# Gated cross-attention and mixture of experts on one core: the opening laid out anew, and y copied one expert earlier

## The chip, the core and the metric

One core of a Trainium2 chip runs the kernel. The metric is the device time of one execution in microseconds (us). The engines are TensorE (PE), VectorE (DVE), ScalarE (ACT), GpSimd (POOL) and SyncE (SP), which issues most transfers.

## What is computed

Each of 32 sequences has 128 positions, so there are 4096 tokens of width 128; each position reads the matrix of its own index (`itok`), and the same for all sequences.

```python
def _L0_xattn_ref(x, layer_idx, weight):
    w = weight[layer_idx]
    return jnp.einsum('bsd,sod->bso', x, w)
...
    shared = jax.nn.relu(xt @ sW1 + sb1) @ sW2 + sb2
    logits = xt @ router_W + router_b
    probs = jax.nn.softmax(logits / T, axis=-1)
    top_p, top_i = jax.lax.top_k(probs, K)
    cw = cw.at[jnp.arange(n)[:, None], top_i].set(top_p)
    h = jax.nn.relu(jnp.einsum('nd,edh->neh', xt, eW1) + eb1)
    ye = jnp.einsum('neh,ehd->ned', h, eW2) + eb2
    routed = jnp.einsum('ned,ne->nd', ye, cw)
...
x = x + jnp.tanh(g_xattn[0]) * _L0_xattn_ref(_layernorm(x, axis=-1), itok_S_0_31, ctx_1024)
x = x + jnp.tanh(g_ffn[0]) * _L0_ffn_ref(_layernorm(x, axis=-1), ...)
```

There are 15 experts, 3 kept for each token, and one shared expert; all hidden widths are 128.

## The kernel before

The tokens are cut into 8 chunks of 16 positions, 512 tokens each (`NCHUNK`, `TOK`). Every chunk takes 16 steps `u`: step 0 is the shared expert, step `u` is expert `u - 1`. All engines run the same two loops over chunk `c` and step `u` (from L640 on PE, L814 on ACT, L1124 on DVE, L397 on POOL), each a queue in order, tied by semaphores.

A step is this. PE multiplies the tokens by the first weights into one of four z banks: `first(c, u)`, three matmuls of 512 columns (L533 to L535), since float32 is made of a rounded high part and a low part of each operand. DVE takes the maximum with minus the bias and multiplies by the expert's gate: `scale(c, u)`, L1038 (L1027 for step 0). ACT rounds the result to its high part: `hi_t`, L766. POOL subtracts for the low part: `low`, L383. Five steps later (`LAG`) PE multiplies by the second weights and adds into `y_bank`: `second`, L559 to L561. What the biases contribute comes by one more matmul, `finish_y` (L577), after the last `second` of the chunk. Then ACT copies `y_bank` out (`copy_y`, L751), and the next chunk's `second` of step 0 waits for `y_copied` (L552), as it overwrites the bank. There are eight slots of t, so PE may run ahead of DVE by the four z banks: `first` waits for `t_ready` of four steps back.

Beside the steps, each chunk's preparation runs during the chunks before it, at steps that the tables L40 to L50 give: layer norm, transposing, the product with the matrices of its positions (`cross`), second norm, router (`router`, `shift_logits`, `exps`, `probabilities`, `top_three`, `gates`), and the transposed gates. SP writes the gates to DRAM and reads them back broadcast to all partitions, four transfers per chunk (`GROUP`, `spread_gates`); the last group waits until the last `scale` of the chunk before. SP also gathers the matrices of the next chunk's positions with 16 copies (`gather`, L240).

The opening is written by hand (L612 to L638 on PE, L787 to L812 on ACT, L1078 to L1122 on DVE). PE transposes the 32 matrices (L416) as they land, ACT and DVE copy them out (L774, L881), the first chunk's cross product reads them at addresses from registers (L443), and its norm (L906), transposing (L470), router (L499, L501) and first five experts follow. Then come 16 products of one column for the bias term (`offsets`, L602), the transposed gates (L513), and the gates of experts 0 to 5 by PE instead of DRAM: a matmul with a selector (`spread_directly`, L571) and a copy by ACT (L758), in turns through one bank.

## Time and profile before

| | us |
|---|---|
| median of 3 runs | 281.28 (281.08 to 283.76) |
| the profiled execution | 282.3 |
| its span, first to last instruction | 280.3 |
| PE busy | 241.8 (86%) |
| POOL busy | 190.2 (68%) |
| DVE busy | 185.2 (66%) |
| ACT busy | 132.2 (47%) |
| granted TensorE clock, mean | 0.949 |

The page says how busy each engine was over the whole span. The forty slices say when; one slice is 7 us. The timeline gives single instructions with the idle time before them and what ended it. PE's durations overlap: matmuls of 512 columns that start every 0.23 us are listed at 0.40 us each.

### The profile page before, as it was taken

How to read it: one execution, taken by the hardware profiler on the slowest of the kernel's cores; microseconds unless marked ns; L12 is line 12 of the kernel's file. 1: busy time of each engine (PE TensorE's matmuls, PEld its weight loads, DVE VectorE, ACT ScalarE, POOL GpSimd, SP SyncE). 2: the span in 40 equal slices, each digit the busy share in tenths (PEclk: the TensorE clock that was granted, in tenths of full speed). 3: DMA queues.
4: the chain of work that ended last, by engine and by line, in shares of the span. 5: the costliest groups of instructions: out<-in, count | busy, mean ns of one | idle time of the engine just before them, and what ended most of it. 6: DMA issues, size and time to landing. Idle time of an engine off the chain costs nothing.

```text
span 280.3 us, 4658 instructions
## 1 busy us (share of the span) xinstructions
PE 241.8 (86%) x1297; PEld 191.2 (68%) x1297; DVE 185.2 (66%) x526; ACT 132.2 (47%) x250; POOL 190.2 (68%) x183
## 2 busy tenths in 40 slices
PE   0873995978977998799979997999799989997993
PEld 0862882766856786678767885788578868885881
DVE  4466717885487877478768777777867586644561
ACT  2323216752475358335662467246734653534430
POOL 5124712975697578658986798679957986869830
PEclk9996667699999999799999999999999999999999
DMA  5994308643596039901793189217901490167011
GB/s 128 289 276 110 99 8 277 211 118 101 150 373 206 0 80 354 314 10 42 257 351 109 42 265 361 89 37 256 375 14 29 170 407 1 44 256 305 1 37 37
DMA packets 29386, 46.19 MB, mean 165 GB/s; under 512 B 4249, under 2 KB 22970, under 8 KB 26418
## 3 DMA queue, kind: packets, MB, share of 16 engines
q1 hardware_dynamic: 28592, 45.76, 50.6%
q10 hardware_dynamic: 770, 0.15, 0.3%
q8 instruction: 10, 0.16, 0.2%
q14 instruction: 14, 0.11, 0.1%
HBM read 36.21 MB, written 2.34 MB: 138 GB/s over the span
## 4 chain that ended last, share of the span: by engine, by line
PE 63%; POOL 10%; issue 8%; DVE 7%; DMA 5%; ACT 3%; SPq 1%; DVEq 0%; POOLq 0%; ACTq 0%
PE y_bank L559 9%; PE z L533 9%; PE y_bank L560 8%; PE y_bank L561 8%; PE z L535 8%; PE z L534 8%; POOL t_lo L383 7%; PE att_bank L460 2%; DMA gates_all<-gates_scratch 2%; PE z L416 2%; DMA gates_all<-in_ctx 2%; PE small_bank L602 2%; ACT y_sb L751 1%; DVE logits L968 1%; PE small_bank L499 1%
## 5 line engine op out<-in xcount | busy, mean ns | idle before, releaser
L383 POOL TENSOR_TENSOR t_lo<-t_all,t_hi 128x512 fp32r<-128x512 f32 x125 | 159.7, 1292 | 60.8 <-ACT t_hi L766 58.9
L1038 DVE SCALAR_TENSOR_TENSOR t_all<-z,neg_b1T,gates_all 128x512 f32<-128x512 f32 x120 | 88.6, 744 | 54.1 <-PE z L535 33.7
L766 ACT ACTIVATE t_hi<-t_all 128x512 fp32r<-128x512 f32 x128 | 79.3, 628 | 71.2 <-DVE t_all L1038 68.8
L559 PE MATMUL y_bank<-t_hi,w_hi 128*128 128x512 f32 x128 | 52.5, 410 | 9.6 <-ACT y_sb L751 9.6
L533 PE MATMUL z<-x_hi,w_hi 128*128 128x512 f32 x127 | 55.3, 435 | 0.0
L560 PE MATMUL y_bank<-t_hi,w_lo 128*128 128x512 f32 x128 | 51.4, 401 | 0.0
L535 PE MATMUL z<-x_hi,w_lo 128*128 128x512 f32 x127 | 51.4, 404 | 0.0
L534 PE MATMUL z<-x_lo,w_hi 128*128 128x512 f32 x127 | 51.2, 403 | 0.0
L561 PE MATMUL y_bank<-t_lo,w_hi 128*128 128x512 f32 x128 | 51.1, 399 | 0.0
L559 PEld LDWEIGHTS y_bank<-t_hi,w_hi 128*128 128x128 f32 x128 | 24.5, 192 | 17.8 <-ACT y_sb L751 12.6
L535 PEld LDWEIGHTS z<-x_hi,w_lo 128*128 128x128 f32 x127 | 24.7, 194 | 6.1
L533 PEld LDWEIGHTS z<-x_hi,w_hi 128*128 128x128 f32 x127 | 24.9, 196 | 5.6 <-issue 1.4
L561 PEld LDWEIGHTS y_bank<-t_lo,w_hi 128*128 128x128 f32 x128 | 24.5, 191 | 6.0
L560 PEld LDWEIGHTS y_bank<-t_hi,w_lo 128*128 128x128 f32 x128 | 24.6, 192 | 5.4
L534 PEld LDWEIGHTS z<-x_lo,w_hi 128*128 128x128 f32 x127 | 24.9, 196 | 4.1
L699 ACT ACTIVATE xn<-x_sb,shift,rstd 128x128 f32<-128x128 f32 x28 | 12.2, 484 | 9.2 <-DVE shift L940 9.2
L687 ACT ACTIVATE xn<-x_sb,shift,rstd 128x128 f32<-128x128 f32 x24 | 10.5, 483 | 9.3 <-DVE shift L864 9.3
L416 PE MATMUL z<-ident,gates_all 128*128 128x128 f32 x32 | 6.3, 365 | 7.9 <-DMA gates_all<-in_ctx 7.9
L864 DVE SCALAR_TENSOR_TENSOR shift<-mean_var,rstd 128x4 f32<-128x4 f32 x6 | 7.5, 1256 | 6.8 <-POOL rstd L347 6.8
L940 DVE SCALAR_TENSOR_TENSOR shift<-mean_var,rstd 128x4 f32<-128x4 f32 x7 | 8.2, 1167 | 5.5 <-POOL rstd L364 5.5
L416 PEld LDWEIGHTS z<-ident,gates_all 128*128 128x128 f32 x32 | 5.3, 194 | 8.4 <-issue 7.8
L345 POOL TENSOR_SCALAR var_eps<-mean_var 128x4 f32<-128x4 f32 x8 | 1.8, 230 | 11.3 <-DVE mean_var L859 11.3
(138 smaller groups left out, 274.3 us busy)
## 6 DMA issues: line engine op xcount, KB each, us to landing
gates_all<-gates_scratch SPq DMA_DIRECT2D x15, 1024.0 KB, 6.8
gates_all<-gates_scratch SPq DMA_DIRECT2D x8, 1280.0 KB, 8.1
ctx_of_pos<-ctxT SPq DMA_DIRECT2D x112, 64.0 KB, 4.7
gates_all<-gates_scratch SPq DMA_DIRECT2D x7, 512.0 KB, 4.3
x_sb<-in_x SPq DMA_DIRECT2D x32, 64.0 KB, 2.1
gates_all<-in_ctx SPq DMA_DIRECT2D x4, 512.0 KB, 7.1
out_dram<-out_sb SPq DMA_DIRECT2D x28, 64.0 KB, 1.7
gates_all<-in_L_ffn_eW SPq DMA_DIRECT2D x1, 512.0 KB, 8.6
```

The lines of the kernel that those rows point to most:

```text
L383: pool.tensor_tensor(t_lo[n][:, :], t[n], t_hi[n][:, :].bitcast(F32), ALU.subtract).then_inc(t_lo_made_pool, 1)
L416: mm = nc.tensor.transpose(z[m % Z_BANKS][:, i * P:(i + 1) * P], ctx_raw[:, n, j + i, :], ident[:, :])
L533: nc.tensor.matmul(zu, w1_hi[:, u, :], x2_hi[p][:, :], start=True, stop=False)
L534: nc.tensor.matmul(zu, w1_hi[:, u, :], x2_lo[p][:, :], start=False, stop=False)
L535: nc.tensor.matmul(zu, w1_lo[:, u, :], x2_hi[p][:, :], start=False, stop=True).then_inc(z_done, 1)
L559: nc.tensor.matmul(y_bank[:, :], w2_hi[:, u, :], t_hi[n][:, :], start=u == 0, stop=False)
L560: nc.tensor.matmul(y_bank[:, :], w2_lo[:, u, :], t_hi[n][:, :], start=False, stop=False)
L561: mm = nc.tensor.matmul(y_bank[:, :], w2_hi[:, u, :], t_lo[n][:, :], start=False, stop=last)
L687: last = nc.scalar.activation(xn[:, i, :], x_sb[:, c * TILES + i, :], ACT.Identity, bias=shift1[:, i:i + 1], scale=rstd1[:, i:i + 1])
L699: last = nc.scalar.activation(xn2[:, i, :], x_sb[:, c * TILES + i, :], ACT.Identity, bias=shift2[:, i:i + 1], scale=rstd2[:, i:i + 1])
L766: nc.scalar.activation(t_hi[n][:, :], t[n], ACT.Copy).then_inc(t_hi_made, 1)
L1038: nc.vector.scalar_tensor_tensor(t[n], z[u % Z_BANKS][:, :], neg_b1T[:, u:u + 1], gates_all[:, u - 1, :], ALU.max, ALU.mult).then_inc(t_re ...
```

## The change

Steady part. The matmul of the bias term now comes first in a chunk instead of last: `offsets_of(c)` replaces `finish_y`, stands at step 5 ahead of `second(c, 0)`, starts the bank, and carries the wait for `y_copied`. The copy of y is queued on ACT after the high part of step 3 instead of step 4 (`Y_COPY`). Chunk 0 keeps its bias matmul at the end. The groups of the gate broadcasts are 2, 2, 4 and 7 experts instead of 2, 4, 4 and 5. A load or a store of a chunk of x or of the output is one transfer instead of four.

Opening. PE first does 30 transposes of the identity into a bank that nobody reads, and 16 and 6 more later (`keep_awake`). Loads of x for chunks 0 and 1 go to ACT's queue. The matrices of chunk 0's positions are copied by DVE (8) and ACT (8), those of chunk 1 by ACT (16, `pick`) instead of SP's gather. Chunk 1's norm moves ahead of the last copies of transposed matrices on DVE. The low parts of the weights are divided anew between DVE and POOL, and POOL waits for the norms before it starts on them. The 16 one-column products are cut in two halves around the transposed gates. Only experts 0 to 3 get their gates by PE, the first two before step 5 and the others after steps 5 and 6. DVE computes the low parts of steps 0, 1 and 5 of chunk 0. The tables for chunks 1 and 2 move some steps of preparation earlier.

In the steady part ACT's queue around the copy of y, before and then now (chunk 2, the same steps; `t_hi3` is the high part of step 3):

```order
L766 ACTIVATE t_hi2<-t_all 128x512
L766 ACTIVATE t_hi3<-t_all 128x512
L766 ACTIVATE t_hi4<-t_all 128x512
L725 ACTIVATE exps_sb<-logits 128x60
L708 ACTIVATE xnT<-flip_bank 128x512
L751 ACTIVATE y_sb<-y_bank 128x512
L766 ACTIVATE t_hi5<-t_all 128x512
```

```order
L804 ACTIVATE t_hi2<-t_all 128x512
L804 ACTIVATE t_hi3<-t_all 128x512
L789 ACTIVATE y_sb<-y_bank 128x512
L804 ACTIVATE t_hi4<-t_all 128x512
L753 ACTIVATE exps_sb<-logits 128x60
L736 ACTIVATE xnT<-flip_bank 128x512
L804 ACTIVATE t_hi5<-t_all 128x512
```

The copy of y stood behind the high part of step 4, the exponentials and the copy of the normed tokens; it now stands directly behind the high part of step 3.

In the opening PE's queue from the one-column products (L602, now L618) to the matmuls of step 5 (L533 and L543), before and then now:

```order
L602 MATMUL small_bank<-biasT,w_raw 128x1 x16
L513 MATMUL flip_bank<-ident,gates_tok 112x128 x4
L559 MATMUL y_bank<-t_hi,w_hi 128x512
L560 MATMUL y_bank<-t_hi,w_lo 128x512
L561 MATMUL y_bank<-t_lo,w_hi 128x512
L571 MATMUL flip_bank<-gatesT_parts,selector 128x512
L460 MATMUL att_bank<-ctx_of_pos,xnT 32x128 x16
L571 MATMUL flip_bank<-gatesT_parts,selector 128x512 x5
L533 MATMUL z<-x_hi,w_hi 128x512
L534 MATMUL z<-x_lo,w_hi 128x512
L535 MATMUL z<-x_hi,w_lo 128x512
```

```order
L618 MATMUL small_bank<-biasT,w_raw 128x1 x8
L523 MATMUL flip_bank<-ident,gates_tok 112x128 x4
L618 MATMUL small_bank<-biasT,w_raw 128x1 x8
L584 MATMUL att_bank<-gatesT_parts,selector 128x512
L570 MATMUL y_bank<-t_hi,w_hi 128x512
L571 MATMUL y_bank<-t_hi,w_lo 128x512
L572 MATMUL y_bank<-t_lo,w_hi 128x512
L584 MATMUL flip_bank<-gatesT_parts,selector 128x512
L471 MATMUL att_bank<-ctx_of_pos,xnT 32x128 x16
L543 MATMUL z<-x_hi,w_hi 128x512
L544 MATMUL z<-x_lo,w_hi 128x512
L545 MATMUL z<-x_hi,w_lo 128x512
```

Five spreads through `flip_bank` stood ahead of step 5; now one of them does, besides the first through `att_bank`, and the transposed gates come after half of the one-column products.

In the opening DVE's queue from the finished gates on (the first row is the end of `gates(0)`), before and then now:

```order
L1007 TENSOR_TENSOR gates_tok<-gates_tok 128x4x15
L1038 SCALAR_TENSOR_TENSOR t_all<-z,neg_b1T,gates_all 128x512
L921 SCALAR_TENSOR_TENSOR x_sb<-att_bank,scales,x_sb 128x512
L1038 SCALAR_TENSOR_TENSOR t_all<-z,neg_b1T,gates_all 128x512
L1058 TENSOR_TENSOR w_lo<-w_raw,w_hi 128x256
L928 BN_STATS bn<-x_sb 128x6 x2
```

```order
L1062 TENSOR_TENSOR gates_tok<-gates_tok 128x4x15
L1102 TENSOR_TENSOR t_lo<-t_all,t_hi 128x512
L1114 TENSOR_TENSOR w_lo<-w_raw,w_hi 128x512
L976 SCALAR_TENSOR_TENSOR x_sb<-att_bank,scales,x_sb 128x512
L983 BN_STATS bn<-x_sb 128x6 x2
L1093 SCALAR_TENSOR_TENSOR t_all<-z,neg_b1T,gates_all 128x512
L1108 TENSOR_TENSOR w_lo<-gates_all,w_hi 128x512
```

The first scale by a gate (L1038, now L1093) stood directly behind the gates; now a low part of t, a low part of w2, the addition of chunk 1's cross product (L976) and two statistics stand between.

The diff, cut to its core:

```diff
-    AB_1 = dict(add=1, stats2=2, rsqrt2=2, shift2=4, norm2=4, transpose2=6, hi=6, lo=7, router=8, logits=8, exps=8,
+    AB_1 = dict(add=0, stats2=0, rsqrt2=1, shift2=2, norm2=2, transpose2=7, hi=6, lo=7, router=9, logits=8, exps=8,
                 choose=9, transpose3=13, copy3=12)
-    A_2 = dict(stats1=5, means1=6, rsqrt1=7, shift1=8, norm1=8, transpose1=10, copy1=10, cross=12, add=13, stats2=14)
-    AB_2 = dict(rsqrt2=0, shift2=1, norm2=1, transpose2=4, hi=4, lo=5, router=6, logits=6, exps=6, choose=7,
-                transpose3=11, copy3=10)
+    A_2 = dict(stats1=4, means1=5, rsqrt1=6, shift1=7, norm1=8, transpose1=10, copy1=9, cross=11, add=12, stats2=13,
+               rsqrt2=15)
+    AB_2 = dict(shift2=0, norm2=0, transpose2=3, hi=3, lo=4, router=5, logits=6, exps=6, choose=7, transpose3=11,
+                copy3=10)
...
-    Y_COPY, Y_TRANSPOSE, Y_ADD = LAG - 1, 10, 11
+    Y_COPY, Y_TRANSPOSE, Y_ADD = LAG - 2, 10, 11
...
-    GROUP = [range(0, 2), range(2, 6), range(6, 10), range(10, E)]
+    GROUP = [range(0, 2), range(2, 4), range(4, 8), range(8, E)]
...
-        return [11, 13, 15] if c == LAST else []
+        return [0, 1, 5] if c == 0 else [11, 13, 15] if c == LAST else []
...
-    W1_LO_DVE = [(0, 4)]
-    W1_LO_POOL = [(4, 6), (6, 8), (8, 10), (10, 12), (12, 14), (14, 16)]
-    W2_LO_POOL = [(0, 2), (2, 4), (4, 6), (6, 8)]
-    W2_LO_DVE = [(8, 10), (10, 12), (12, 14), (14, 16)]
+    W1_LO_POOL = [(0, 2), (2, 4), (4, 6), (6, 8), (8, 10), (10, 12)]
+    W1_LO_DVE = [(12, 16)]
+    W2_LO_POOL = [(4, 6), (6, 8)]
+    W2_LO_DVE = [(0, 4), (8, 12), (12, 16)]
...
-                rows = x.rearrange("b (c q i) d -> c q b (i d)", q=Q, i=TILES)[c, q, :, :]
-                eng.dma_start(tiles_of(c)[32 * q:32 * q + 32, :], rows).then_inc(x_loaded[c], 16)
+            rows = x.rearrange("b (c q i) d -> c q b (i d)", q=Q, i=TILES)[c]
+            eng.dma_start(tiles_of(c), rows).then_inc(x_loaded[c], 16)
...
+                if own[0] == 0 and c == 2:
+                    sp.wait_ge(first_cross, 2)
...
-            gather(1)
-            load_x(sp, 3)
+            gather(2, range(0, 10))
             write_gates(0)
 
+            sp.wait_ge(ctx_transposed, CTX_BANKS)
+            spread_gates(0, range(DIRECT, DIRECT + 1))
             sp.wait_ge(w1_lo_dve, len(W1_LO_DVE))
             sp.wait_ge(w1_lo_pool, len(W1_LO_POOL))
-            sp.wait_ge(ctx_transposed, CTX_BANKS)
-            spread_gates(0, range(DIRECT, len(GROUP)))
-            gather(2)
+            spread_gates(0, range(DIRECT + 1, len(GROUP)))
+            gather(2, range(10, POS))
...
             rsqrt1(1)
             rsqrt_first(0)
             rsqrt_first(1)
-            lo_w1(0)
-            lo_w1(1)
+
+            pool.wait_ge(first_normed, 2)
+            for n in range(0, 4):
+                lo_w1(n)
+            pool.wait_ge(gates_done, 1)
+            pool.wait_ge(w2_lo_dve, 1)
             for n in range(len(W2_LO_POOL)):
                 lo_w2(n)
-            low(0, 0)
-            for n in range(2, len(W1_LO_POOL)):
+            for n in range(4, len(W1_LO_POOL)):
                 lo_w1(n)
...
-                pe.wait_ge(ctx_gathered[c % 2], 16 * POS * ((c + 1) // 2))
                 if c == 1:
+                    pe.wait_ge(picked_second, 1)
+                    pe.wait_ge(direct_gate_copied, 1)
...
-                if u == 0 and c > 0:
-                    pe.wait_ge(y_copied, c)
...
+                if c > 0:
+                    pe.wait_ge(y_copied, c)
                 pe.wait_ge(gatesT_parts_copied, c + 1)
-                mm = nc.tensor.matmul(y_bank[:, :], off_rows[:, :], gatesT_parts[c % 2][:, :], start=False,
-                                      stop=c < LAST)
-                if c < LAST:
+                mm = nc.tensor.matmul(y_bank[:, :], off_rows[:, :], gatesT_parts[c % 2][:, :], start=c > 0, stop=c == 0)
+                if c == 0:
                     mm.then_inc(y_done, 1)
...
+            def keep_awake(n, bank):
+
+                for _ in range(n):
+                    nc.tensor.transpose(bank[:, 0:P], ident[:, :], ident[:, :])
+
             pe.wait_ge(ident_made, 2)
+            keep_awake(30, y_bank)
             for m in range(CTX_BANKS):
                 transpose_ctx(m)
                 if m == 3:
                     transpose_xn(0)
+                if m == 5:
+                    transpose_xn(1)
             cross_first(0)
+            cross_first(1)
+            keep_awake(16, z[3])
+            transpose_first(0)
             pe.wait_ge(biases_loaded, 64)
             nc.tensor.transpose(BIAS_BANK[:, 0:NE], b1rows[:, :], ident[0:NE, 0:NE])
             nc.tensor.transpose(BIAS_BANK[:, NE:2 * NE], b2rows[:, :], ident[0:NE, 0:NE])\
               .then_inc(biases_transposed, 1)
-            cross_first(1)
-            transpose_xn(1)
-            transpose_first(0)
+            keep_awake(6, z[3])
             transpose_first(1)
-            first_of_all()
-            for u in range(1, 5):
-                first(0, u)
-            offsets()
+            first_two()
+            first(0, 2)
+            first(0, 3)
+            first(0, 4)
+            offsets(range(0, 8))
             transpose_gates(0)
+            offsets(range(8, NE))
+            spread_directly(0)
             second(0, 0)
-            spread_directly(0)
+            spread_directly(1)
             cross(1)
-            spread_directly(1)
...
-                    if c == 0 and 1 <= u <= 4:
-                        spread_directly(u + 1)
+                    if c == 0 and u in (5, 6):
+                        spread_directly(u - 3)
+                    if c > 0 and u == LAG:
+                        offsets_of(c)
                     if u >= LAG and (c > 0 or u > LAG):
                         second(c, u - LAG)
                     elif c > 0 and u < LAG:
                         second(c - 1, NE + u - LAG)
-                    if u == LAG - 1 and c > 0:
-                        finish_y(c - 1)
+                    if c == 1 and u == LAG - 1:
+                        offsets_of(0)
...
             act.dma_start(idx_raw[:, :], itok.rearrange("(a n) -> a n", a=1)).then_inc(idx_loaded, 16)
+            load_x(act, 0)
+            load_x(act, 1)
...
+                if c == 0:
+                    parts()
+                    copy_spread(0)
+                    whole()
+                else:
+                    whole()
+                    parts()
...
+                return nc.scalar.activation(ctx_of_pos[c][:, n, :],
+                                            ctxT[:, bass.ds(at[c * POS + n - 2 * TILES], 1), :].rearrange("p a o -> p (a o)"),
+                                            ACT.Copy)
...
-            for q in range(Q):
-                own = slice(32 * q, 32 * q + 32)
-                src = flip_bank[:, :].rearrange("p (i t) -> p i t", i=TILES)[:, :, own]
-                last = nc.scalar.activation(xnT_first[:, :, q, own], src, ACT.Copy)
-            last.then_inc(xnT_copied, 1)
+            copy_xnT(0)
             copy_ctx(4)
             copy_ctx(6)
+            act.wait_ge(ctx_copied_act, CTX_BANKS // 2)
+            act.wait_ge(ctx_copied_dve, CTX_BANKS // 2)
+            for i in range(TILES):
+                for q in (2, 3):
+                    last = pick(0, TILES * q + i)
+                last.then_inc(picked_act, 1)
             hi_w1(0, 4)
+            copy_xnT(1)
+            for n in range(0, 6):
+                pick(1, n)
+            hi_first(0)
             hi_w1(4, 8)
-            hi_first(0)
-            copy_xnT(1)
             hi_first(1)
-            hi_w2(0, 8)
+            for n in range(6, POS):
+                last = pick(1, n)
+            last.then_inc(picked_second, 1)
             exps(0)
             hi_t(0, 0)
+            hi_w2(0, 8)
+            copy_gates(0)
+            copy_spread(1)
             hi_w1(8, 16)
-            copy_gates(0)
-            copy_spread(0)
-            copy_spread(1)
-            hi_w2(8, 16)
...
-                    if c == 0 and 1 <= u <= 4:
+                    if c == 0 and u in (1, 2):
                         copy_spread(u + 1)
+                    if c == 0 and u == 1:
+                        hi_w2(8, 16)
...
             stats1(0)
             means1(0)
+            stats1(1)
+            means1(1)
+            copy_ctx(1)
             norm1_early(0)
-            copy_ctx(1)
+            copy_ctx(3)
+            norm1_early(1)
...
-            for m in (3, 5, 7):
-                copy_ctx(m)
-            stats1(1)
-            means1(1)
-            norm1_early(1)
+            copy_ctx(5)
+            copy_ctx(7)
+            dve.wait_ge(ctx_copied_act, CTX_BANKS // 2)
+            dve.wait_ge(ctx_copied_dve, CTX_BANKS // 2)
+            for i in range(TILES):
+                for q in (0, 1):
+                    n = TILES * q + i
+                    last = nc.vector.tensor_copy(ctx_of_pos[0][:, n, :],
+                                                 ctxT[:, bass.ds(at[n], 1), :].rearrange("p a o -> p (a o)"))
+                last.then_inc(picked_dve, 1)
             add_first(0)
             stats_first(0)
             add_first(1)
+            stats_first(1)
             norm_first(0)
-            stats_first(1)
+            norm_first(1)
             lo_first(0)
-            norm_first(1)
             lo_first(1)
-            lo_w1(0)
...
             gates(0)
+            low(0, 0)
+            lo_w2(0)
...
-                    if u > 0 and on_dve(c, u - 1):
+                    if u > 0 and on_dve(c, u - 1) and (c > 0 or u > 1):
                         low(c, u - 1)
+                    if c == 0 and u == 2:
+                        split_offsets()
                     if c == 0 and u == 4:
-                        split_offsets()
-                    if c == 0 and u == 5:
                         copy_offsets()
-                    if c == 0 and 2 <= u < 2 + len(W2_LO_DVE):
-                        lo_w2(u - 2)
+                    if c == 0 and u == 3:
+                        lo_w2(1)
+                    if c == 0 and u == 1:
+                        lo_w1(0)
+                    if c == 0 and u == 6:
+                        lo_w2(2)
```

## Rows read from the trace of the kernel before

**Rows 1.** Page, section 2: TensorE's granted clock in forty slices.

```profile
PEclk9996667699999999799999999999999999999999
```

**Rows 2.** Stages: window, length, busy time (x count) of PE, PEld, DVE, ACT, POOL; PEclk; DMA.

```profile
84.00:115.50 31.50, 27.70 (x164) 21.91 (x162) 24.39 (x69) 17.21 (x35) 24.04 (x22) 1.00 0.55 178
...
115.50:145.50 30.00, 28.31 (x153) 22.31 (x153) 21.43 (x61) 15.49 (x31) 22.80 (x21) 0.94 0.53 171
...
145.50:174.20 28.70, 26.93 (x153) 21.25 (x153) 21.46 (x62) 15.49 (x31) 22.91 (x21) 1.00 0.60 196
...
255.40:280.00 24.60, 19.79 (x87) 15.58 (x87) 10.92 (x16) 7.72 (x14) 12.04 (x10) 0.99 0.17 54
```

**Rows 3.** Page, section 5, the group that starts the second products.

```profile
L559 PE MATMUL y_bank<-t_hi,w_hi 128*128 128x512 f32 x128 | 52.5, 410 | 9.6 <-ACT y_sb L751 9.6
```

**Rows 4.** Timeline of one boundary: start, us, engine, line, operation [idle before it].

```profile
142.53 0.40 PE L561 MATMUL y_bank<-t_lo,w_hi 128*128 128x512 f32 x1
...
143.35 0.47 PE L533 MATMUL z<-x_hi,w_hi 128*128 128x512 f32 x1
...
145.78 0.50 PE L559 MATMUL y_bank<-t_hi,w_hi 128*128 128x512 f32 x1 [1.49 <-ACT y_sb L751]
...
144.66 0.58 ACT L708 ACTIVATE xnT<-flip_bank 128x512 f32<-128x512 f32 x1
...
145.14 0.59 ACT L751 ACTIVATE y_sb<-y_bank 128x512 f32<-128x512 f32 x1
...
143.69 0.78 DVE L968 TENSOR_TENSOR logits<-logits,logit_max 128x60 f32<-128x60 f32 x1
```

**Rows 5.** Timeline of PE in the opening.

```profile
26.72 0.80 PE L541 MATMUL z<-x_hi,w_hi 128*128 128x512 f32 x1 [0.47 <-ACT x_hi L714]
...
34.33 4.45 PE L602 MATMUL small_bank<-biasT,w_raw 128*128 128x1 f32 x32
...
38.65 1.08 PE L513 MATMUL flip_bank<-ident,gates_tok 128*112 128x128 f32 x4
...
50.12 0.63 PE L533 MATMUL z<-x_hi,w_hi 128*128 128x512 f32 x1
...
62.84 0.63 PE L432 MATMUL flip_bank<-ident,xn 128*128 128x128 f32 x4 [1.67 <-ACT xn L687]
...
83.33 0.50 PE L559 MATMUL y_bank<-t_hi,w_hi 128*128 128x512 f32 x1 [1.03 <-ACT y_sb L751]
```

**Rows 6.** Timeline of DVE in the opening.

```profile
14.82 0.69 DVE L881 COPY ctxT<-z 128x512 f32<-128x512 f32 x1 [0.37 <-PE z L416]
...
19.22 0.48 DVE L888 SCALAR_TENSOR_TENSOR x_sb<-att_bank,scales,x_sb 128x256 f32<-128x256 f32 x1
...
24.07 1.43 DVE L906 TENSOR_SCALAR xn<-x_sb,mean_var,rstd 128x128 f32<-128x128 f32 x2 [0.45 <-POOL rstd L354]
...
35.42 0.69 DVE L1007 TENSOR_TENSOR gates_tok<-gates_tok 128x60 fp32r<-128x60 f32 x1
...
42.61 0.75 DVE L1038 SCALAR_TENSOR_TENSOR t_all<-z,neg_b1T,gates_all 128x512 f32<-128x512 f32 x1 [6.51 <-ACT gates_all L758]
```

**Rows 7.** By source line: duration min/median/max ns, first and last start us, form.

```profile
L416 PE MATMUL z<-ident,gates_all x32: 272/421/476, 7.9 to 14.5; 128*128 128x128 f32 x32
...
L796 ACT ACTIVATE t_all<-flip_bank x4: 272/281/298, 12.6 to 13.1; 128x128 f32<-128x128 f32 x4
...
L872 DVE TENSOR_SCALAR xn<-x_sb,mean_var,rstd x8: 340/342/346, 8.1 to 19.0; 128x128 f32<-128x128 f32 x8
```

**Rows 8.** Page, section 6: gate broadcasts of 1024 and 1280 KB; SP's timeline, the last one.

```profile
gates_all<-gates_scratch SPq DMA_DIRECT2D x15, 1024.0 KB, 6.8
...
gates_all<-gates_scratch SPq DMA_DIRECT2D x8, 1280.0 KB, 8.1
...
168.96 0.64 SPq L257 DMA_DIRECT2D gates_all<-gates_scratch  x1
```

**Rows 9.** Timeline of the end: the last output transfers.

```profile
276.62 1.79 ACTq L844 DMA_DIRECT2D out_dram<-out_sb  x4
```

190 lines of the change are left out of this document (102 added, 88 removed).

## The prediction

> **What bounds the kernel now.** I read the slices of the page first. TensorE's granted clock [rows 1] is full, but for the slices from 21 to 56 us, with 0.6 or 0.7 in most of them, and one of 0.7 after 119 us. Then a table of stages [rows 2]: in the chunk from 145.5 to 174.2 PE is busy 26.93 of 28.70 us, DVE 21.46, POOL 22.91. So PE is the bound of every later chunk, and only what keeps it idle can be won. The page names one such thing: the second products waited 9.6 us in all for ACT's copy of y [rows 3]. The timeline of one boundary shows how [rows 4]: PE's last product of the chunk starts at 142.53, DVE ends the shifted logits at 144.47, ACT copies the normed tokens from 144.66 and y only from 145.14, and PE goes on at 145.78 after 1.49 us of nothing. The opening is read from the timelines of PE and DVE [rows 5, 6]: PE does its first expert product at 26.72, 16 one-column products take it 4.45 us from 34.33, and step 5 starts at 50.12 only. DVE waits 6.51 us until 42.61 for the first gate. Until 83.33 the opening and chunk 0 take 83.3 us, where two later chunks take 57.
>
> **Steady part.** The copy of y now waits only for the last product of the chunk and stands ahead of the high part of step 4, of the exponentials and of the normed tokens. That product starts at 142.53 and takes 0.40, ACT's copy takes 0.59 [rows 4]: y is there at about 143.65 with 0.1 for two semaphores. PE in the meantime has a transposing and the three products of step 5, which begin at 143.35 and fill some 0.7 us, until 144.05. So the new wait, at the bias matmul, is hidden. In the last two chunks no transposing stands there, which costs 0.2 us each. There are seven waits in the 9.6 us; the first is the 1.03 at 83.33 [rows 5], which I count with the opening. The other six are 8.6, and I take 8.3 of them. The bias matmul moves and costs the same. Queued behind the waiting copy on ACT is the high part of step 4, which POOL needs; it comes 0.5 us later, and POOL has 5.8 us of slack per chunk [rows 2], PE needs it five steps on.
>
> The groups of 2, 2, 4 and 7 experts: the last broadcast is 1792 KB instead of 1280. SP issued it at 168.96 [rows 8]; scaled from 8.1 us it takes 11.3 and lands at about 179, as SP saves 1.3 us by single transfers. It is now needed at step 9, about 180.1 by the old time with the y wait taken off, instead of two steps later. Worth nothing, and hidden by 1 to 3 us only. That no low part of t is on DVE in chunks 1 to 6 was so before; it moves nothing.
>
> The half clock around 119 us: the chunk from 115.5 has 28.31 us of busy PE for the 26.93 of the next [rows 2]. It follows a y wait. With that gone I take 1.3 us; the bounds are 0 and 1.4. In the chunk from 84 PE idles 3.8 us [rows 2], 1.5 of them the y wait; of the other 2.3, which stand behind norms and POOL, I take 0.9, bounds 0 and 2.3. At the end ACT issued four transfers in 1.79 us from 276.62 [rows 9]; one takes about a quarter: 1.2 us, bounds 0.5 and 1.4.
>
> **Opening, to the first expert product.** The last copy of a transposed matrix ended at 15.5, the first addition on DVE began at 19.22 [rows 6]; chunk 1's norm lay between. Now the matrices are asked for 1.8 us earlier and PE is awake for them, but chunk 1's norm stands ahead of the last two copies on DVE. I put their end at 14.0, bounds 13.3 and 14.8. Then DVE picks eight matrices. No row has such a copy; the nearest are ACT's copies of 128x128, four started within 0.5 us or 0.17 apart, and DVE's norm at 0.34 [rows 7]. At 0.25, nearer to DVE's own row with overlap, it is 2.0, bounds 1.4 and 2.7. The addition begins at 16.0 instead of 19.22. From there it was 7.5 us to the product at 26.72. A norm took 1.43 there, beside POOL's low parts [rows 6]; POOL now waits, and both halves follow without a break: 5.0 by my estimate, bounds 4.2 and 6.5. ACT's 14 picks of this stretch take 2.4 to 4.8 us and may hold it up by 1. The first product: 21.0 instead of 26.72.
>
> **Opening, to step 5.** The five experts and the router took 7.6 us at half clock [rows 1, 5]. At full clock it is 3.8, and 0.7 more as step 4's bank waits for DVE: 25.5. Half of the one-column products, 2.2: 27.7. The gates were whole at 36.1 [rows 6], 9.4 after the first product; now 6.6, at 27.6, with the router at full clock and POOL silent beside the last four operations. So the transposing starts at 27.7 instead of 38.65 [rows 5]. Then the second half of the one-column products to 30.4, spread and copy 0.9, one more copy 0.6, a spread, chunk 1's cross product 1.1, on DVE the addition 0.75 and a statistic 0.45, which now stand ahead of the first scale: 35.1 instead of 42.61. Step 5 on PE follows at 35.9. It was 50.12, because five spreads and copies in turns stood before it. **14.2 us earlier.**
>
> **Chunk 0 after it.** From step 5 to 83.33 it was 33.2 us. Off go the 1.67 at 62.84 [rows 5], whose preparation is a step earlier in the tables, and 0.9 of smaller waits and of the first y wait. New is PE's wait for the transposed offsets: DVE splits them after the second scale and a low part of t (0.7), at about 39, and the spread for expert 2 stands behind it, so step 7 comes 5.6 us after step 5 instead of 4.3: 1.3 more. DVE, with 2.1 us of low parts added, sets the pace there, PE idles, and I add 2.0 for a clock at half after that. 33.9: the boundary falls at 69.8 instead of 83.3, 13.5 us. Bounds: 7, if DVE's queue gives back what PE won, and 17, if the clock holds.
>
> **Sum.** 13.5 + 8.3 + 1.3 + 0.9 + 1.2 = 25.2 us off the span of 280.3: 255.1. Around the span lay 2.0 us in the profiled execution, 257.1; the median of the runs is 1.0 below that execution. I forecast 256.1.
>
> **A rule against the fillers.** The transposings of the matrices, the first work PE had, ran from 7.9 us at 421 ns in the median and came down to 272 [rows 7], with nothing but transposings before. So transposing raised the clock here. The Trainium skill ("TensorE: Matmul & The Clock Gate", Part 4: PE-mode transpose) says that the full clock does not engage for transposes, as they do not count as busy in the same way. By that rule the trace disagrees.
>
> **Rivals.**
> 1. DVE's queue keeps the opening. The addition of chunk 1 and two statistics stand ahead of the first scale, low parts and weights behind it; if PE only waits for them, the opening gives the 5.7 us of the first product and little more. For it: after the first scale every step of DVE has such work behind it. Against: DVE has idled 6.51 us before that scale, and its additions come to some 2 us. 7 instead of 13.5: 262.6. Chance 0.18.
> 2. Fillers of transposings do not keep the clock. The stretch at 21.0 stays at 7.6 instead of 4.5, the ones behind it lose 2 more: 5.1 us, 261.2. Against it stand the rows above. This is what the Trainium skill's rule would make of it. Chance 0.08.
> 3. The y wait only moves: ACT, held by the copy, delays the high part of step 4, POOL falls behind, and PE waits in a second product. 1.2 us at six boundaries, 263.3. Against: POOL's slack. Chance 0.05.
> 4. Slower: the last broadcast lands late in every chunk. If it must let a group of 1024 KB pass, it takes 11.3 + 6.8 = 18.1 us [rows 8] where 12.4 are left after its issue at 167.7. 5.7 late, seven times, 40 us: 296. It costs from 12.4 on, and the change turns slower at 16. Against: the bytes ahead of it are the same as before in all. Chance 0.04.
>
> My forecast has 0.60, its own range is 250 to 262; 0.05 is left for what I don't see. The range 249 to 266 takes in rivals 1 to 3. About 1% is what a measurement of this kernel tells from no change: faster 0.93, within 0.03, slower 0.04.
>
> **What would show it.** In the changed profile: no wait of the bias matmul over 0.3 us at boundaries; the first expert product at 21, step 5's at 36, the first bias matmul that starts a bank near 70; a granted clock of 1.0 from 20 to 30 us; ACT's picks near 0.25 us. Wrong would be an idle PE before a matmul that waits for a scale with a broadcast as its releaser, or picks that take twice as long.

## The result and the profile after

The changed kernel takes 284.74 us (median of 4 runs, 283.62 to 286.21), the kernel before beside it 281.18: a ratio of 1.015, 95% interval 1.008 to 1.023. It is 1.5% slower, where 256.1 us and "faster" were forecast, and it lies outside the range of 249 to 266. The profiled execution took 286.21 us, its span is 284.2.

The slices of the page first, against [rows 1]:

```profile
PEclk9857795599999999999999997999999999997997
```

The full clock was forecast from 20 us on. It fell at about 12 us and is in part lost until 56, and single slices of 0.7 have come into the later chunks. The grouped rows of the page say what PE waited for, with [rows 3] to compare:

```profile
L441 PE MATMUL flip_bank<-ident,xn 128*128 128x128 f32 x28 | 5.3, 320 | 14.8 <-DVE xn L925 11.7
L906 DVE BATCH_NORM_STATS2 bn<-x_sb 128x6 f32<-128x128 f32 x32 | 6.9, 276 | 12.8 <-DMA x_sb<-in_x 12.8
L509 PE MATMUL small_bank<-router_parts,x_hi 128*128 128x32 f32 x32 | 7.2, 253 | 7.1 <-issue 7.1
```

The 9.6 us behind ACT's copy of y are gone from the top. In their place stand 11.7 us in which PE waits for a norm on DVE, DVE itself waits 12.8 for x to land, and PE waits 7.1 at the router's products, for which the page names no releaser. The boundary of two chunks now looks like this (timeline of PE; [rows 4] before):

```profile
202.87 0.39 PE L545 MATMUL z<-x_hi,w_lo 128*128 128x512 f32 x1
203.10 0.40 PE L593 MATMUL y_bank<-gatesT_parts,off_rows 80*128 80x512 f32 x1
203.34 0.40 PE L570 MATMUL y_bank<-t_hi,w_hi 128*128 128x512 f32 x1
```

PE goes from one chunk into the next without a gap: this part of the change does what the forecast says. The opening does not (timelines of DVE and PE, with [rows 5, 6] to compare):

```profile
12.55 0.87 DVE L906 BATCH_NORM_STATS2 bn<-x_sb 128x6 f32<-128x128 f32 x4 [9.58 <-DMA x_sb<-in_x]
17.01 0.87 DVE L906 BATCH_NORM_STATS2 bn<-x_sb 128x6 f32<-128x128 f32 x4 [3.17 <-DMA x_sb<-in_x]
18.21 0.66 DVE L934 COPY ctxT<-z 128x512 f32<-128x512 f32 x1
25.33 0.69 DVE L934 COPY ctxT<-z 128x512 f32<-128x512 f32 x1 [1.83 <-PE z L427]
...
1.51 5.00 PE L632 MATMUL y_bank<-ident 128*128 128x128 f32 x30 [1.51 <-POOL ident L331]
6.35 1.91 PE L427 MATMUL z<-ident,gates_all 128*128 128x128 f32 x16
19.95 1.11 PE L441 MATMUL flip_bank<-ident,xn 128*128 128x128 f32 x4 [11.69 <-DVE xn L925]
33.99 0.73 PE L552 MATMUL z<-x_hi,w_hi 128*128 128x512 f32 x2 [0.47 <-ACT x_hi L742]
49.25 0.79 PE L543 MATMUL z<-x_hi,w_hi 128*128 128x512 f32 x1 [2.05 <-DVE t_all L1093]
```

x of chunk 0 is there at 12.55 us (5.25 in the kernel before) and that of chunk 1 at 17.01. All copies of the matrices on DVE stand behind these statistics, and the first expert product starts at 33.99, not at 21.0.

In the later chunks SP waits for its own transfer. First the SP rows of one chunk of the changed kernel, then what SP and DVE waited for over the whole of it (us in total, times, longest):

```profile
158.02 0.65 SPq L276 DMA_DIRECT2D out_dram<-out_sb  x1
158.72 0.45 SPq L259 DMA_DIRECT2D gates_scratch<-gatesT  x1
164.51 1.51 SPq L269 DMA_DIRECT2D gates_all<-gates_scratch  x3
...
SPq L269 <- DMA gates_scratch<-gatesT: 34.1, 7, 6.1
DVE t_all L1093 <- DMA gates_all<-gates_scratch: 16.6, 8, 5.4
```

and the same wait of SP in the kernel before:

```profile
SPq L257 <- DMA gates_scratch<-gatesT: 9.0, 7, 2.5
```

The 30 KB of gates that are written behind the store of 256 KB take 5.8 us to land. The broadcasts start that much later, and DVE waits for them 16.6 us in all. How this reaches PE, in the same chunk:

```profile
168.70 0.75 DVE L1093 SCALAR_TENSOR_TENSOR t_all<-z,neg_b1T,gates_all 128x512 f32<-128x512 f32 x1 [0.96 <-DMA gates_all<-gates_scratch]
169.37 0.68 DVE L1002 TENSOR_TENSOR x_lo<-flip_bank,x_hi 128x512 fp32r<-128x512 f32 x1
170.15 0.26 PE L509 MATMUL small_bank<-router_parts,x_hi 128*128 128x32 f32 x1 [1.35 <-issue]
172.16 0.63 PE L571 MATMUL y_bank<-t_hi,w_lo 128*128 128x512 f32 x1
```

The scale that waits for the broadcast holds up the low part of the next tokens, which is queued behind it on DVE, and PE's router products need that low part. That wait of 1.35 us is one of those behind the 7.1. After it PE's products start 0.43 us apart for 3 us (172.16 to 175.15), so its clock was at 1.2 GHz, as in the slices of 0.7.

By intervals of the changed kernel (first product at 33.99, step 5 at 49.25, first boundary at 86.41, span 284.2) the span is off the forecast's 255.1 by 13.0 up to the first product, 0.4 to step 5, 3.3 in chunk 0 and 12.5 after it: 29.1 us.

### The profile page after: what moved, and what is told of

The parts are those of the page before. It is cut to its first block, busy times and chain, and to the rows that moved or that the text cites. A ratio compares the mean times of both kernels' runs of the same rounds, so it can differ in the third digit from the quotient of the medians.

```text
span 284.2 us, 4736 instructions
## 1 busy us (share of the span) xinstructions
PE 243.8 (86%) x1347; PEld 194.1 (68%) x1347; DVE 184.8 (65%) x536; ACT 136.6 (48%) x269; POOL 183.9 (65%) x177
## 4 chain that ended last, share of the span: by engine, by line
PE 51%; POOL 17%; issue 13%; DMA 9%; DVE 4%; ACT 2%; ACTq 0%; DVEq 0%; SPq 0%; POOLq 0%
POOL t_lo L391 15%; PE y_bank L571 6%; PE z L543 6%; PE y_bank L572 6%; PE y_bank L570 6%; PE z L545 6%; PE z L544 6%; DMA x_sb<-in_x 5%; DMA gates_scratch<-gatesT 2%; PE att_bank L471 2%; PE z L632 2%; DMA gates_all<-gates_scratch 1%; PE small_bank L618 1%; PE z L427 1%; PE flip_bank L441 1%
## 5 line engine op out<-in xcount | busy, mean ns | idle before, releaser
L391 POOL TENSOR_TENSOR t_lo<-t_all,t_hi 128x512 fp32r<-128x512 f32 x122 | 155.8, 1291 | 50.7 <-ACT t_hi L804 49.4
L1093 DVE SCALAR_TENSOR_TENSOR t_all<-z,neg_b1T,gates_all 128x512 f32<-128x512 f32 x120 | 88.3, 744 | 43.9 <-PE z L545 22.6
L543 PE MATMUL z<-x_hi,w_hi 128*128 128x512 f32 x126 | 54.1, 429 | 2.8 <-DVE t_all L1093 2.8
L570 PE MATMUL y_bank<-t_hi,w_hi 128*128 128x512 f32 x128 | 51.4, 402 | 0.1
L545 PE MATMUL z<-x_hi,w_lo 128*128 128x512 f32 x126 | 50.8, 403 | 0.0
L543 PEld LDWEIGHTS z<-x_hi,w_hi 128*128 128x128 f32 x126 | 24.3, 193 | 8.7 <-DVE t_all L1093 3.7
L570 PEld LDWEIGHTS y_bank<-t_hi,w_hi 128*128 128x128 f32 x128 | 24.5, 192 | 6.2 <-issue 0.5
L441 PE MATMUL flip_bank<-ident,xn 128*128 128x128 f32 x28 | 5.3, 320 | 14.8 <-DVE xn L925 11.7
L725 ACT ACTIVATE xn<-x_sb,shift,rstd 128x128 f32<-128x128 f32 x28 | 12.2, 484 | 10.5 <-DVE shift L995 10.5
L906 DVE BATCH_NORM_STATS2 bn<-x_sb 128x6 f32<-128x128 f32 x32 | 6.9, 276 | 12.8 <-DMA x_sb<-in_x 12.8
L441 PEld LDWEIGHTS flip_bank<-ident,xn 128*128 128x128 f32 x28 | 3.9, 164 | 16.4 <-DVE xn L925 11.9
L713 ACT ACTIVATE xn<-x_sb,shift,rstd 128x128 f32<-128x128 f32 x24 | 10.5, 483 | 8.0 <-DVE shift L918 8.0
L509 PE MATMUL small_bank<-router_parts,x_hi 128*128 128x32 f32 x32 | 7.2, 253 | 7.1 <-issue 7.1
L509 PEld LDWEIGHTS small_bank<-router_parts,x_hi 128*128 128x128 f32 x32 | 6.1, 190 | 9.4 <-issue 9.1
```

The costliest lines, as they stand in the source:

```text
L391: pool.tensor_tensor(t_lo[n][:, :], t[n], t_hi[n][:, :].bitcast(F32), ALU.subtract).then_inc(t_lo_made_pool, 1)
L441: mm = nc.tensor.transpose(bank[:, i * P:(i + 1) * P], source[:, i, :], ident[:, :])
L509: nc.tensor.matmul(small_bank[:, i * 2 * NE:(i + 1) * 2 * NE], x2_hi[p][:, sl], router_parts[:, :, :].rearrange("p h e -> p (h e)"), start ...
L543: nc.tensor.matmul(zu, w1_hi[:, u, :], x2_hi[p][:, :], start=True, stop=False)
L545: nc.tensor.matmul(zu, w1_lo[:, u, :], x2_hi[p][:, :], start=False, stop=True).then_inc(z_done, 1)
L570: nc.tensor.matmul(y_bank[:, :], w2_hi[:, u, :], t_hi[n][:, :], start=c == 0 and u == 0, stop=False)
```

## Experiments

**Theory S:** the single transfers of 256 KB land late and hold up what is queued behind them. **Rivals:** ACT's queue delays x whatever the size (Q); the new groups of the broadcasts cause the later waits (B).

### Four transfers again, in one place or both, and the single ones alone in the kernel before

`a_four` has the loop over four groups of 32 partitions back in loads and stores (the waits count 16 * Q), `a_stores4` in the stores only, `a_loads4` in the loads only; `b_one` is the kernel before with the change's single transfers:

```diff
 def store(c):
     sp.wait_ge(out_ready, c + 1)
-    rows = out.rearrange("b (c q i) d -> c q b (i d)", q=Q, i=TILES)[c]
-    sp.dma_start(rows, out_sb[c % 2][:, :, :].rearrange("p i d -> p (i d)")).then_inc(out_stored[c % 2], 16)
+    for q in range(Q):
+        rows = out[:, c * POS + TILES * q:c * POS + TILES * q + TILES, :]
+        sp.dma_start(rows.rearrange("b i d -> b (i d)"),
+                     out_sb[c % 2][32 * q:32 * q + 32, :, :].rearrange("p i d -> p (i d)"))\
+          .then_inc(out_stored[c % 2], 16)
```

> The changed kernel with every load of x and every store of the output in four transfers of 64 KB again, as before; x of chunks 0 and 1 stays on ACT's queue. Theory S (a single transfer of 256 KB lands several us later than four of 64 KB, and what is queued behind it on the same queue lands later with it): the first x lands by about 8 us instead of 12.5 and the statistics on DVE start then, the opening gets 4 to 8 us shorter, the write of the gates lands in some 2 us instead of 5.8, and PE's 7.1 us of waits for the router's transposed gates go: 266 to 273 us in all. Rival Q (it is ACT's queue that holds x up, whatever the size of its transfers): the first statistics stay near 12.5 us, and only the steady chunks gain, 275 to 279. Rival B (the new groups of the gates' broadcasts cause the steady waits): the write of the gates stays over 4 us, 283 to 286.

> The changed kernel with only the stores in four transfers, the loads of x single. Theory S: the opening is that of the changed kernel (first statistics at 12.5 us), the gates' write lands in 2 to 3 us, each later chunk is 1 us or more shorter: 275 to 279 us. Rival B (groups of the broadcasts): 283 to 286.

> The changed kernel with only the loads of x in four transfers, the stores single. Theory S: the first statistics start by 8 us, the first boundary of chunks falls 4 to 8 us earlier than 86.4, the later chunks stay at 27 to 30 us each: 277 to 281 us. Rival Q (ACT's queue): within 1 us of the changed kernel's 284.7.

> The kernel before, with the loads of x and the stores as single transfers and nothing else changed; x of chunks 0 and 1 stays on SP's queue. Theory S: the first statistics start several us later than 5.3, and the gates' write takes 5 to 6 us instead of 1.6; the old layout has more room between that write and the first scale that needs it, so some of it is hidden: 286 to 296 us. If size does not matter: within 1 us of 281, or 1 us less, as the queue issues in less time.

| kernel | median us | ratio to before (95%) | first boundary | from it to the end |
|---|---|---|---|---|
| changed | 284.74 | 1.015 (1.008 to 1.023) | 86.41 | 197.8 |
| a_loads4 | 280.75 | 0.995 (0.991 to 0.999) | 80.81 | 198.3 |
| a_stores4 | 273.39 | 0.969 (0.963 to 0.974) | 87.75 | 184.8 |
| a_four | 267.31 | 0.948 (0.943 to 0.954) | 80.34 | 184.7 |
| b_one | 304.27 | 1.082 (1.073 to 1.090) | 84.29 | 216.2 |

The boundaries are starts of the first product of a bank, the last column is the span less that. `a_four` and `a_loads4` came inside their expected ranges, `a_stores4` 1.6 us below its range and `b_one` 8 us above. The single loads cost 6.1 us (273.39 less 267.31), all in the opening; the single stores cost 13.4, all in the later chunks; both together 17.4. In the kernel before the same two edits cost 23 us, and nearly all of it after the first boundary (216.2 for 197.0). SP in `a_four`, the same chunk:

```profile
149.59 1.76 SPq L278 DMA_DIRECT2D out_dram<-out_sb  x4
151.39 0.46 SPq L260 DMA_DIRECT2D gates_scratch<-gatesT  x1
153.02 1.30 SPq L270 DMA_DIRECT2D gates_all<-gates_scratch  x3
...
SPq L270 <- DMA gates_scratch<-gatesT: 8.4, 7, 1.9
```

It issues for 1.1 us longer and is rid of 4.2 us of waiting; DVE's wait for the broadcasts falls from 16.6 us to 1.4 over the whole kernel. Rival B falls: the groups are the new ones here too. Rival Q falls for the loads only in part: x on ACT's queue lands at 9.12 us, better than 12.55 and still worse than 5.25. Whether that is the queue or the matrices that land beside it, no run separates.

### Is it the size of a transfer, or how it is cut?

Loads are in four transfers in both; `a_stores_i` cuts a store in four by token of a group, `a_stores2` in two by halves of the partitions:

```diff
+    rows = out.rearrange("b (c q i) d -> c i q b d", q=Q, i=TILES)[c]          # a_stores_i
+    for i in range(TILES):
+        sp.dma_start(rows[i], out_sb[c % 2][:, i, :]).then_inc(out_stored[c % 2], 16)
...
+    for q in (0, 2):                                                          # a_stores2
+        rows = out.rearrange("b (c q i) d -> c q b (i d)", q=Q, i=TILES)[c, q:q + 2]
+        sp.dma_start(rows, out_sb[c % 2][32 * q:32 * q + 64, :, :].rearrange("p i d -> p (i d)"))\
+          .then_inc(out_stored[c % 2], 16)
```

> The changed kernel with loads of x in four transfers by groups of 32 partitions, and each store also in four transfers of 64 KB, but cut by token of a group (512 B of each of 128 partitions) instead of by groups of 32 partitions, so that the slowest dimension of each transfer is 4 long as in the single one. Theory E (a transfer runs on only as many of the 16 DMA engines as its slowest dimension allows, so here 4): the store is as slow as the single one or slower, the write of the gates behind it lands in 5 us or more, 279 to 286 us. Rival N (what counts is the number and size of transfers): as with four transfers by partitions, 266 to 269.

> The changed kernel with loads of x in four transfers, and each store in two of 128 KB, each over 64 partitions, with a slowest dimension of 2. Theory E: each runs on 2 engines only, both on the same two, so the store takes twice the time of the single one (some 11 us), the gates land 5 us later still, in each of seven chunks: 295 to 320 us. Rival N (size): between four transfers and one, 268 to 279.

Measured: 306.08 us for two transfers, slower than one, and 269.94 for the four by token. The share of the 16 DMA engines that is busy, in half microseconds while the store runs, tells more (views of stages; the last two columns are that share and GB/s). One transfer, changed kernel:

```profile
162.00:162.50 0.50, 0.50 (x4) 0.41 (x3) 0.50 (x4) 0.50 (x2) 0.26 (x1) 1.00 0.28 107
162.50:163.00 0.50, 0.50 (x4) 0.41 (x3) 0.50 (x1) 0.50 (x2) 0.47 (x1) 1.00 0.25 94
```

and ahead of these, just after its start:

```profile
159.50:160.00 0.50, 0.50 (x4) 0.41 (x3) 0.23 (x1) 0.00 (x0) 0.50 (x2) 1.00 0.32 20
160.00:160.50 0.50, 0.50 (x4) 0.41 (x3) 0.50 (x1) 0.00 (x0) 0.50 (x1) 1.00 0.27 12
```

Four by groups of partitions, `a_four`:

```profile
150.50:151.00 0.50, 0.50 (x4) 0.41 (x3) 0.00 (x0) 0.45 (x1) 0.50 (x1) 1.00 0.57 148
151.50:152.00 0.50, 0.50 (x4) 0.41 (x3) 0.50 (x1) 0.00 (x0) 0.50 (x1) 1.00 0.52 135
```

Two, `a_stores2`:

```profile
165.50:166.00 0.50, 0.50 (x6) 0.50 (x5) 0.50 (x1) 0.50 (x1) 0.50 (x1) 1.00 0.11 37
166.50:167.00 0.50, 0.50 (x4) 0.42 (x3) 0.00 (x0) 0.50 (x2) 0.42 (x3) 1.00 0.13 49
```

Four by token, `a_stores_i`:

```profile
152.00:152.50 0.50, 0.50 (x4) 0.41 (x3) 0.50 (x1) 0.00 (x0) 0.50 (x1) 1.00 0.29 87
152.50:153.00 0.50, 0.50 (x4) 0.41 (x3) 0.50 (x2) 0.00 (x0) 0.50 (x1) 1.00 0.28 82
```

The share is about 4/16 where the slowest dimension of the transfer is 4, 2/16 where it is 2, and half of the engines where it is 32. There SP's issuing is the limit by my estimate: it issues a transfer of 64 KB every 0.44 us, which is 149 GB/s, near the 135 to 148 measured. Each busy engine moves 16 to 24 GB/s in all four (148 over 0.57 of 16 in the one case, 107 over 0.28 of 16 in another). So the share of engines goes with the shape of a transfer and not with its size: two transfers of half the bytes are slower than one. The Trainium skill ("DMA: Bandwidth & Descriptors", "Why a DMA increments its semaphore by 16 and not by 1") says that a transfer is spread over the largest k up to 16 that divides the slowest dimension of both of its access patterns; these shares agree with it.

But the share is not the whole of it. `a_stores_i` has the share of the single store and was expected at 279 us or more; it took 269.94, which is 10.8 less than the single one (`a_loads4`, 280.75) and 2.6 more than `a_four`. From the issue of the store to the first broadcast it takes 5.09 us (150.35 to 155.44), the single one 6.49, the four by partitions 3.43, two 8.88. The layout absorbs most of the first 1.7 us over 3.43 (2.6 us in all for seven chunks) and gives little cover beyond: 13.4 us at 3.06, 38.8 at 5.45. Where the four parts gain their 1.4 us on the single one the stages show: for a microsecond after its start the single transfer keeps 0.27 to 0.32 of the engines busy and moves only 12 to 20 GB/s (0.18 to 0.21 and 8 to 16 at the same place in `a_loads4`), while `a_stores_i` moves 72 GB/s or more a quarter microsecond after its first bytes. Why the single one starts so slowly stays open; the gates' write is issued 0.70 us behind it there, 2.49 us behind the first part in `a_stores_i`, and no run separates this.

### The order around y alone

`b_y` is the kernel before with the bias product opening the bank at step 5 (ACT's copy of y at step 3, waiting for the chunk's last second product):

```diff
+                    if c > 0 and u == LAG:
+                        offsets_of(c)
-                    if u == LAG - 1 and c > 0:
-                        finish_y(c - 1)
+                    if c == 1 and u == LAG - 1:
+                        offsets_of(0)
```

> The kernel before with one part of the change alone: the bias product opens the bank at step 5 and the copy of y is asked for at step 3. By the forecast's term the waits of seven boundaries go: 8 to 9 us less, 271.5 to 274. Rival: the wait moves to another place of PE, 278 to 281.

268.45 us, 12.9 less than before (0.954, 0.950 to 0.959), more than I had expected. The chunks are 30.48, 26.92, 26.90, 26.91, 26.11 and 23.71 us long, 32.40, 30.05, 28.66, 28.65, 27.33 and 25.25 before: 11.3 us, where the forecast has 10.5 for the same (8.3, 1.3 and 0.9). This one part brings nearly as much as the whole change with its transfers mended (267.31, 0.943 to 0.954): all the rest of the change adds 1.1 us to it, and the two intervals overlap. At the first boundary `b_y` is already 1.3 us ahead of the kernel before and `a_four` 3.0, where the forecast has 13.5.

### What holds the opening: x, its queue, and DVE's order

`a_four_sp` puts x back on SP in the old places, `a_xfirst` both x ahead of the matrices; `a_order` leaves x as in `a_four_sp` and moves DVE's work (and PE's transposing of chunk 1 behind the cross product):

```diff
             stats1(0)                      # a_order, DVE
             means1(0)
-            stats1(1)
-            means1(1)
-            copy_ctx(1)
             norm1_early(0)
+            copy_ctx(1)
             copy_ctx(3)
-            norm1_early(1)
...
             copy_ctx(5)
+            stats1(1)
+            means1(1)
             copy_ctx(7)
```

> The changed kernel with four transfers throughout, and x of chunks 0 and 1 back on SP's queue in the old places (chunk 0 ahead of the matrices, chunk 1 behind them). If the rest of the missing gain is x that comes late on ACT's queue: the first statistics start at about 5.3 us as in the kernel before instead of 9.1, the first expert product at about 24 instead of 27.6, the first boundary of chunks at 76 to 77 instead of 80.3, and the time is 262.5 to 265. Rival P (the order of work on PE, DVE and ACT sets the opening, not x): the first expert product stays at 27 or later, 266 to 268.

> The changed kernel with four transfers and x on SP's queue in the old places (chunk 1 behind the matrices, it landed at 14.7 us so), but on DVE the statistics of chunk 1 stand behind the third of its four copies, chunk 1's norm behind the second addition of chunk 0, and on PE its transposing behind the cross product. Theory X: no copy of a matrix waits for chunk 1's x, the last ends near 16.3 instead of 23.1, the first expert product starts at 25 to 26.5 instead of 30.43: 264 to 266.5 us against the 270.0 of the same kernel in the other order. Rival M: 268 to 270.

> The changed kernel with four transfers throughout, and both x of chunks 0 and 1 asked for on SP's queue ahead of the matrices. Theory X (in the new order DVE stands at the statistics of chunk 1, ahead of its copies of the matrices and of chunk 0's norm, so the landing of chunk 1's x sets the opening: 11.07 us with x on ACT's queue, 14.71 with chunk 1 behind the matrices on SP's): it lands by 7.5 us, the matrices some 2 us later than in the kernel before, so the last copy ends near 17 instead of 19.7 and 23.1, and the first expert product starts at 24.5 to 25.5 instead of 27.63 and 30.43: 263.5 to 265.5 us. Rival M (the landing of the matrices sets it): they land last now, and the product stays at 27.5 or later, 267 to 270.

| kernel | us | x of chunk 0, 1 there | last copy ends | first product | step 5 | boundary |
|---|---|---|---|---|---|---|
| a_four | 267.31 | 9.12, 11.07 | 19.7 | 27.63 | 43.21 | 80.34 |
| a_four_sp | 270.00 | 5.27, 14.71 | 23.1 | 30.43 | 45.66 | 82.80 |
| a_order | 267.69 | 5.24, 14.71 | 16.6 | 27.18 | 43.02 | 81.25 |
| a_xfirst | 263.32 | 4.93, 6.62 | 15.3 | 22.53 | 38.51 | 76.91 |

`a_four_sp` missed: x of chunk 0 came 3.9 us sooner and the kernel was 2.7 us slower. Its rows on DVE say why:

```profile
5.27 0.87 DVE L912 BATCH_NORM_STATS2 bn<-x_sb 128x6 f32<-128x128 f32 x4 [2.30 <-DMA x_sb<-in_x]
14.71 0.87 DVE L912 BATCH_NORM_STATS2 bn<-x_sb 128x6 f32<-128x128 f32 x4 [8.16 <-DMA x_sb<-in_x]
15.92 0.66 DVE L940 COPY ctxT<-z 128x512 f32<-128x512 f32 x1
16.49 1.11 DVE L931 TENSOR_SCALAR xn<-x_sb,mean_var,rstd 128x128 f32<-128x128 f32 x4
```

DVE stands for 8.16 us before the statistics of chunk 1, with chunk 0's norm and its first copy of a matrix ready behind. From this I formed theory X, that chunk 1's x sets the opening. In `a_order` the last copy ends 6.5 us sooner with x where it was, and in `a_xfirst`:

```profile
6.62 0.87 DVE L912 BATCH_NORM_STATS2 bn<-x_sb 128x6 f32<-128x128 f32 x4 [0.41 <-DMA x_sb<-in_x]
14.56 0.69 DVE L940 COPY ctxT<-z 128x512 f32<-128x512 f32 x1 [0.58 <-PE z L434]
```

Both bear it out; `a_xfirst` had its first product 2 us sooner than expected (22.53 for 24.5 to 25.5) and a time 0.2 us below the range. Rival M falls: PE finds the first matrices at 8.47 us in `a_xfirst`, at 6.41 in `a_four`, and yet `a_xfirst` is 4.0 us faster. `a_order` came 0.7 us late with its first product and 1.2 us with its time: PE's transposing of chunk 1, behind the cross product, waited 1.94 us for the norm, and the 16 fillers behind it took 3.07 us, 1.96 in `a_xfirst`. The granted clock was 0.50 (1.2 GHz) from 18 to 24 us in the one and 1.00 (2.4 GHz) in the other.

### Fillers

`a_nofill` is `a_four` without the 52 filling transposings; `b_y_fill` is `b_y` with 30 of them ahead of the first matrix, and 12 and 16 in the two waits for chunk 0's norms.

> The changed kernel with four transfers, x on ACT's queue, and without any of the 52 filling transposings. If they keep TensorE's clock up: PE has been idle for most of the 14 us before its first expert product, the first five experts and the router run at 1.2 GHz and take 7 us or more instead of 4.5, the one-column products after them 0.5 to 2 us more: 270 to 273 us. If transposings do nothing for the clock, or its gain is eaten by later waits: 266 to 268.

> The kernel before with the new order around y (268.45 us so far) and with filling transposings alone: 30 before the first matrix, 12 and 16 in the two waits for chunk 0's norms, nothing else of the opening changed. If they keep the clock up: the first five experts and the router take 4.5 us instead of 7.4, the 32 one-column products 3.7 instead of 4.75, the transposed gates start at 36.2 instead of 38.6, as they also need the gates of DVE, and the time is 265 to 266.5. If not: 268 to 269.

Without them 272.05 us, 4.7 more than `a_four`. The first product starts 0.8 us sooner (26.79 for 27.63), as there is less in front of it, but step 5 starts at 46.26 instead of 43.21. The same product of the first experts in `a_nofill`, then in `a_four` (timeline of PE; a start to the next is 0.43 at 1.2 GHz, 0.23 at 2.4):

```profile
31.22 0.63 PE L548 MATMUL z<-x_hi,w_hi 128*128 128x512 f32 x1
```

```profile
30.02 0.39 PE L548 MATMUL z<-x_hi,w_hi 128*128 128x512 f32 x1
```

The granted clock says the same. Two stages of `a_four`, then one of `a_nofill` (the last three columns are the clock, the share of the DMA engines and GB/s):

```profile
24.00:25.00 1.00, 1.00 (x7) 1.00 (x6) 0.74 (x5) 0.27 (x2) 0.54 (x2) 0.50 0.00 0
26.00:27.00 1.00, 1.00 (x10) 0.89 (x9) 0.46 (x2) 0.85 (x2) 0.89 (x2) 1.00 0.24 72
```

```profile
26.00:27.00 1.00, 0.53 (x3) 0.21 (x2) 0.23 (x1) 0.65 (x3) 1.00 (x2) 0.50 0.24 71
```

In `a_four` the clock is at 0.50 from 22 us on, PE runs nothing but fillers from 22.31 to 25.5, and it is back at 1.00 by 26. In `a_nofill` it is at 1.00 until 24, PE stands idle for 2.65 us before 24.37, and it stays at 0.50 from 24 to 34. So transposings alone brought the clock back. The row in the prediction, 421 ns coming down to 272, could not show that by itself, as the granted clock reads 1.00 there from the first microsecond. The Trainium skill ("TensorE: Matmul & The Clock Gate", Part 4) says that the full clock does not engage for transposes. By that rule the fillers would have brought nothing, and the trace disagrees.

In `b_y_fill` the clock is there too (first experts at 2.4 GHz, boundary at 78.92 instead of 82.05), but the medians are 267.74 and 268.45 with runs from 266.76 to 270.41: the gain of 2 us or more that I expected is not shown. So the gain from fillers is shown for `a_four` only.

### Chunk 0 behind step 5

With both x ahead, 38.4 us remain from step 5 to the boundary, where 33.9 were forecast.

```diff
-    AB_1 = dict(add=0, stats2=0, rsqrt2=1, shift2=2, norm2=2, ...)    # x_add
+    AB_1 = dict(add=1, stats2=2, rsqrt2=2, shift2=4, norm2=4, ...)
-    split_offsets() at u == 2, copy_offsets() at u == 4, transpose_offsets() at u == 5    # x_off
+    split_offsets() at u == 4, copy_offsets() at u == 5, transpose_offsets() at u == 7
-    A_2: transpose1=10, copy1=9, cross=11, add=12, stats2=13          # x_three, with both others
+    A_2: transpose1=11, copy1=10, cross=12, add=13, stats2=14
```

> The version with both x ahead of the matrices (263.32 us), and chunk 1's addition behind the second scale on DVE, its statistics behind the third, the norm two steps later, as in the kernel before. Rival 1's mechanism (what DVE has ahead of the first scale is given back by PE): the first scale by a gate starts at 35.3 instead of 37.7, step 5 on PE at 36.2 instead of 38.5, the boundary 2 us or more earlier than 76.9: 260.5 to 262 us. If PE's wait only moves to the next steps: 263 to 264.

> The version with both x ahead of the matrices (263.32 us), and the offsets split on DVE behind the fifth scale and transposed on PE at step 7 instead of step 5. Theory O (the spread for expert 2 stands behind that transposing on PE and makes the next scale late): PE's 1.58 us wait for the offsets and DVE's 1.59 us wait for the spread go, the boundary is 1.5 to 2.5 us earlier: 261 to 262. If those waits are taken by others: 263 to 264.

> Both of these moves. If the two waits stand one after the other on the path they add up: 258.5 to 260.5 us, chunk 0 from step 5 at 36 us or less. If one hides the other: 260.5 to 262.

> Both moves, and chunk 2's transposing, copy, cross product, addition and statistics one step later. If PE's 2.33 us wait for chunk 2's norm is a matter of that step alone: 1 to 2.3 us less than with both moves, 257 to 259.5. If a later step waits instead, for the logits or gates of chunk 2: as with both moves, within 0.5 us, or slower.

| kernel | us | ratio to before (95%) | first product | step 5 | boundary |
|---|---|---|---|---|---|
| a_xfirst | 263.32 | 0.936 (0.929 to 0.943) | 22.53 | 38.51 | 76.91 |
| x_add | 265.57 | 0.947 (0.939 to 0.955) | 23.51 | 36.79 | 78.53 |
| x_off | 262.02 | 0.935 (0.927 to 0.943) | 23.37 | 38.86 | 75.62 |
| x_both | 264.02 | 0.943 (0.934 to 0.951) | 23.31 | 36.06 | 76.58 |
| x_three | 263.40 | 0.943 (0.934 to 0.951) | 23.28 | 36.72 | 75.47 |

In all four the first product starts 0.8 to 1.0 us later than in `a_xfirst`, where none of these edits acts, so only what follows it can be compared. `x_off` does what theory O says: from the first product to the boundary it takes 52.25 us instead of 54.38. `x_add` and `x_both` missed both of their ranges, and `x_three` is within 0.6 us of `x_both`. In `x_add` step 5 starts 13.3 us after the first product instead of 16.0, but the time is lost again:

```profile
46.33 0.77 PE L577 MATMUL y_bank<-t_hi,w_hi 128*128 128x512 f32 x1 [3.35 <-POOL t_lo L398]
49.22 1.09 PE L497 MATMUL flip_bank<-ident,xn 128*128 128x128 f32 x4 [1.26 <-ACT xn L730]
```

The later statistics hold POOL at chunk 1's rstd, the low parts of t are queued behind it, and PE waits 3.35 us for one. From step 5 to the boundary it takes 41.7 us instead of 38.4. So the addition ahead of the first scale is no worse a place. The fastest version is `x_off`: 262.02 us, 0.935 of the kernel before. The kernel before ran at 279.73 us beside it and at 281.46 beside `a_xfirst`, and the two ratios agree within their intervals; that it is the faster of the two rests on the stretch from the first product to the boundary in one profile of each.

## Why the prediction was wrong

- **The failed step: "one takes about a quarter" (at the end), and "SP saves 1.3 us by single transfers" (in the chunks).** I priced the single transfers by SP's time to issue and never by their landing. The row for it stood in the page of before, 64 KB in 2.1 us for x; that 256 KB in one piece need not land like four pieces was not asked, nor was the gates' write behind them named, though that queue was mine to walk through. 17.4 us of the 28.6 (284.74 to 267.31). At the end of the program, where 1.2 us were to be won, the interval from the last boundary is 27.3 us instead of 24.6, and 24.3 in `a_four`; one transfer did not take a quarter of the issue time of four, but 1.09 us for 1.79 on ACT.
- **The second: "chunk 1's norm stands ahead of the last two copies on DVE. I put their end at 14.0".** The norm does, but the statistics of chunk 1 stand ahead of all four, and with them the landing of its x, on a queue where no row had shown it. With x there by 6.6 us the last copy ends at 15.3 and the product starts at 22.53 for my 21.0. Between `a_four` and `a_xfirst` that is 4.0 us. Of the 7.2 then left, 1.5 lie before the first product, 1.1 before step 5 and 4.5 in chunk 0.
- **Chunk 0 behind step 5** was forecast at 33.9 us and takes 38.4 (37.2 in the changed kernel). 1.6 are the early split of the offsets (36.8 in `x_off`). The 1.67 us wait for chunk 2's norm, which I took off, was 2.30. The rest stays open. The granted clock is at 0.50 from 30 us to 46 in `a_xfirst`, for which the sum had 2.0 us.
- **Right in the mechanism:** the y waits and the clock behind them (11.3 measured for 10.5), and that fillers give the first experts the full clock.
- **Right in the number, in part by luck:** from the first product to step 5 15.3 us for 14.9. Up to the transposed gates it was 6.1 for 6.7, and from there 9.1 for 8.2, with PE at half clock from 42 us on, which that sum did not have: chunk 1's cross product takes 1.94 us for 1.1. After the first boundary, once the stores are mended, 184.7 for 185.3: the chunks gave 12.0 us for 10.5 and the end 0.3 for 1.2. DVE's 8 picks took 1.18 us for 2.0, below the bound of 1.4.
- **Rivals.** 1 (DVE's queue keeps the opening): PE does wait 2.05 us for the scale behind the addition, but with the addition moved back step 5 came 2.7 us sooner after the first product and 3.3 us were lost behind it, to POOL. Its size is what came once transfers and x are mended: the first boundary lies 6.4 us before the old one in `a_xfirst` and 7.7 in `x_off`, near this rival's 7 and far from 13.5. Step 5 came 11.6 us sooner in `a_xfirst`, and chunk 0 behind it gave 5.2 back. 2 (fillers): `a_nofill` and the granted clock of `a_four` speak against it. 3 (the y wait moves): no such wait in `b_y`. 4 (the broadcasts land late in every chunk, slower): the place and the sign are the ones that came, the mechanism is another one: the transfer itself took 9.5 us where 11.3 were reckoned, but it was asked for too late, behind a store.

## What to carry to other kernels

Before transfers are merged, look at the shape of the merged one: here its slowest dimension, not its bytes, went with the share of the DMA engines that ran it, and what was queued behind it paid. A load moved to another queue, and work moved ahead of other work on an in-order engine, have to be priced together: the operation that waits for the transfer brings its whole queue to a stand. And a change of several parts is worth taking apart: one of them, the order around y, was worth 12.9 us by itself.

## What was not expected of the hardware

Two transfers of 128 KB kept only 0.11 to 0.15 of the DMA engines busy while they ran alone, at 37 to 49 GB/s, and cost 38.8 us against four of 64 KB. A single one of 256 KB moved only 12 to 20 GB/s for a microsecond after its start. And 64 KB loads from ACT's queue landed 3.9 us later than the same loads issued first on SP's, where they had 512 KB transfers of SP beside them and not behind them.
